# Masking outer thirds of the scores, two heads to a maximum, and casts moved between engines

## What was changed

The scores of a head now open the bank and the mask follows: only the first and third 32 keys of each block of 96 are masked, plus one small matmul for the middle third of the second query block of the batch. Where two heads stand in one slot, one VectorE instruction takes the maxima of both banks, which are now one tensor of two banks; head 5 moves from slot 13 to slot 12. The second bf16 part is cast by ScalarE at the end of slots 2 and 3. `hbar` is held once, and its product with `wgv` is made by two matmuls of 64 rows. Two small VectorE operations of the routing become one. The fillers before the first expert are 13 and, behind the transposes, 5 more.

```diff
-S1_NEXT = {10: [0, 1], 11: [2, 3], 12: [4], 13: [5], 14: [6, 7], 15: [8, "M0"], 16: [9, 10]}
+S1_NEXT = {10: [0, 1], 11: [2, 3], 12: [4, 5], 14: [6, 7], 15: [8, "M0"], 16: [9, 10]}
...
-        ps = [top.enter_context(nc.psum_tensor(f"bank{i}", [P, 512], F32)) for i in range(8)]
+        pair = top.enter_context(nc.psum_tensor("bank0_and_1", [P, 1024], F32))
+        ps = [pair[:, 0:512], pair[:, 512:1024]] + [top.enter_context(nc.psum_tensor(f"bank{i}", [P, 512], F32)) for i in range(2, 8)]
...
                     def job_GV(job, b, p, m):
                         r = bank(job)
                         for k in range(KD):
-                            last = mm(r[:, 0:LD], hbar[:, k, :, :], wgv_s[:, k, :], start=(k == 0), stop=(k == KD - 1))
+                            for i in range(2):
+                                last = mm(r[i * NL:(i + 1) * NL, 0:LD], hbar[:, k, :], wgv_s[:, k, :], start=(k == 0), stop=(k == KD - 1))
...
                         r = s1_bank(b, h)
-                        for a in range(P // QB):
-                            mm(r[QB * a:QB * a + QB, 0:NT * SEEN], ident_b[:, QB * a:QB * a + QB], mask_q[:, :, :], start=True, stop=False,
-                               skip_group_check=True)
                         for w in range(S // QB):
                             t, a = divmod(w, P // QB)
-                            last = mm(r[QB * a:QB * a + QB, t * SEEN:(t + 1) * SEEN], q_st[p][0:KS_ROWS, h, w * QB:(w + 1) * QB],
-                                      k_st[p][0:KS_ROWS, h * S + w * QB:h * S + w * QB + SEEN], start=False, stop=(w == S // QB - 1),
-                                      skip_group_check=True)
+                            mm(r[QB * a:QB * a + QB, t * SEEN:(t + 1) * SEEN], q_st[p][0:KS_ROWS, h, w * QB:(w + 1) * QB],
+                               k_st[p][0:KS_ROWS, h * S + w * QB:h * S + w * QB + SEEN], start=(t == 0), stop=False,
+                               skip_group_check=True)
+
+                        def thirds(ap):
+                            return ap.rearrange("p (t c j) -> p t c j", t=NT, c=SEEN // QB)
+
+                        mm(r[0:QB, QB:2 * QB], ident_b[:, 0:QB], mask_q[:, 0, QB:2 * QB], start=False, stop=False, skip_group_check=True)
+                        for a in range(P // QB):
+                            last = mm(thirds(r[QB * a:QB * a + QB, 0:NT * SEEN])[:, :, 0:3:2, :], ident_b[:, QB * a:QB * a + QB],
+                                      thirds(mask_q[:, :, :].rearrange("p t j -> p (t j)"))[:, :, 0:3:2, :], start=False,
+                                      stop=(a == P // QB - 1), skip_group_check=True)
                         last.then_inc(s1_full.sem, 1)
...
+                    def second_part(b, m):
+                        act.wait_ge(rest_ready.sem, rest_ready.at(b, m + 1))
+                        nc.scalar.activation(parts[m][:, 1, :], rest[m % 2][:, :], ACT.Copy).then_inc(p2_ready.sem, 1)
+
                     def tail(kind, s, c, slot):
+                        for m, name in enumerate(("A.Q0", "A.K0", "A.Q1", "A.K1")):
+                            if name in SLOT_JOBS[slot] and (s, name) in JOB_AT:
+                                second_part(s + 1, m)
...
-                            chained(v.tensor_reduce(hbar[:, k, 0, :], hT[:, k, :].rearrange("p (n c) -> p n c", c=CH), AX_X, ALU.add),
-                                    hbar_chain, b, k + 1)
-                            v.tensor_copy(hbar[:, k, 1, :], hbar[:, k, 0, :]).then_inc(hbar_ready.sem, 1)
+                            v.tensor_reduce(hbar[:, k, :], hT[:, k, :].rearrange("p (n c) -> p n c", c=CH), AX_X, ALU.add
+                                            ).then_inc(hbar_ready.sem, 1)
...
-                        dve.wait_ge(rest_ready.sem, rest_ready.at(b, m + 1))
-                        v.tensor_copy(parts[m][:, 1, :], rest[m % 2][:, :]).then_inc(p2_ready.sem, 1)
...
-                        v.tensor_scalar(to[:, :, ROW_T], rows[:, :, ROW_T], float(S), None, ALU.add)
-                        v.tensor_scalar(to[:, :, ROW_G], rows[:, :, ROW_G], 4.0, None, ALU.add)
+                        v.tensor_tensor(to[:, :, ROW_T:ROW], rows[:, :, ROW_T:ROW], bc(row_step[:, :].unsqueeze(1), [P, NT, 2]), ALU.add)
...
+                    def take_two(b, h):
+
+                        n = S1_ORDER.index(h)
+                        assert n % 2 == 0 and S1_ORDER[n + 1] == h + 1
+                        dve.wait_ge(s1_full.sem, s1_full.at(b, n + 2))
+                        v.tensor_reduce(nmx[:, :, h:h + 2].rearrange("p t h -> p h t"),
+                                        pair[:, :].rearrange("p (n c) -> p n c", n=2)[:, :, 0:NT * SEEN].rearrange("p n (t j) -> p n t j", t=NT),
+                                        AX_X, ALU.max, negate=True).then_inc(s1_free.sem, 2)
...
                     def s1_jobs(b, jobs):
+                        if len(jobs) == 2 and isinstance(jobs[0], int) and isinstance(jobs[1], int):
+                            take_two(b, jobs[0])
+                            return
...
-                    for _ in range(8):
-                        mm(YA[0][:, 0:P], ident[:, :], ident[:, :], start=True, stop=True)
+                    def keep_busy(n):
+
+                        for _ in range(n):
+                            mm(YA[0][:, 0:P], ident[:, :], ident[:, :], start=True, stop=True)
+
+                    keep_busy(13)
                     transpose_rows(0, 0, 0)
+                    keep_busy(5)
```

More of the change, by code:

```diff
@@ L263, in adaln_moe_kernel @@
             hT_h, hT_l = sb("hT_h", [P, KD, S], F32R), sb("hT_l", [P, KD, S], F32R)
-            hbar = sb("hbar", [P, KD, 2, NL])
+            hbar = sb("hbar", [P, KD, NL])
             mod_b = sb("mod_b", [P, 2, KD])
@@ L316, in adaln_moe_kernel @@
             turn = sb("turn", [1, 1])
+            row_step = sb("row_step", [P, 2])
             lg = sb("lg", [P, NT, E])
@@ L366, in adaln_moe_kernel @@
             ones_set = sem("ones_rows_set")
-            blanks, N_BLANKS = sem("buffers_blanked"), 16
+            blanks, N_BLANKS = sem("buffers_blanked"), 18
             c_inn, wq_in, wk_in = sem("cond_in"), sem("wq_in"), sem("wk_in")
@@ L380, in rows_head @@
                 return w_.rearrange("p k (g r h) -> p (k g) r h", g=2, r=HD)
-            hbar_chain = sig("hbar_chain", KD)
             gate_chain, mx_chain = sig("gate_chain", 1), sig("max_chain", 8)
@@ L531, in job_GK @@
                         for k in range(KD):
-                            last = mm(r[:, 0:NL], wgk_s[:, k, :], hbar[:, k, 0, :], start=(k == 0), stop=(k == KD - 1))
+                            last = mm(r[:, 0:NL], wgk_s[:, k, :], hbar[:, k, :], start=(k == 0), stop=(k == KD - 1))
                         last.then_inc(ring_full, 1)
@@ L1337, in prelude @@
                         g.memset(rows[:, :, ROW_G], -1.0).then_inc(blanks, 1)
+                        g.memset(row_step[:, 0:1], float(S)).then_inc(blanks, 1)
+                        g.memset(row_step[:, 1:2], 4.0).then_inc(blanks, 1)
                         g.memset(oh_after[:, 0:NT - 1, :], 0.0).then_inc(blanks, 1)
```

## The program it belongs to

```python
i = jnp.arange(W)[:, None]
j = jnp.arange(2 * W)[None, :]
base = (j > i) & (j <= i + W)
mask = base[None, :, :] & blk0
sc = jnp.einsum('bhnid,bhnjd->bhnij', Qb, Kw) / np.sqrt(D)
sc = jnp.where(mask[None, None], sc, -jnp.inf)
p = jax.nn.softmax(sc, axis=-1)
out = jnp.einsum('bhnij,bhnjd->bhnid', p, Vw)
...
GK = _pool_to_latents(x @ wgk)      # mean over 8 tokens
...
h = jax.nn.relu(jnp.einsum('ecd,edh->ech', dispatch, w1))
expert_out = jnp.einsum('ech,ehd->ecd', h, w2)
```

## The kernel as it stood

| | |
|---|---|
| time, median of 3 (lowest to highest) | 745.99 us (745.61 to 748.89) |
| profiled execution: its time, its span | 749.56 us, 747.8 us |
| granted TensorE clock, mean | 0.951 |
| busy: TensorE, VectorE, ScalarE, GpSimd | 676.6, 534.6, 413.4, 349.4 us |
| VectorE cast of a part (L930), 80 to 400 us: count, mean | 24, 570 ns |
| VectorE sum into `hbar` (L917), 80 to 400 us: count, mean | 12, 672 ns |
| TensorE mask matmuls waiting for maxima, 80 to 400 us | 12.5 us, 17 times |

### One profiled run, no edit

The page is one execution under the profiler, slowest core; times in us unless marked ns, Lnnn a source line. Parts: engine busy times, 40 slices in busy tenths (PEclk is TensorE's granted clock), DMA queues, the critical chain, the costliest instruction groups (busy, mean ns, idle before and its releaser), DMA issues. The chain is left out here.

```text
span 747.8 us, 22799 instructions
## 1 busy us (share of the span) xinstructions
PE 676.6 (90%) x9058; PEld 580.7 (78%) x9058; DVE 534.6 (71%) x1464; ACT 413.4 (55%) x864; POOL 349.4 (47%) x365
## 2 busy tenths in 40 slices
PE   7789889899999898999987888799999999999995
PEld 6557668677777686777775765499999999999994
DVE  6767658988889889888785556457776577775662
ACT  3326657666667676666674561255664565654550
POOL 5303104446344354454443341235677666776656
PEclk8858999999999999999999789889999999999998
DMA  7934995856165263571543433475666666676411
GB/s 203 248 89 125 270 213 164 238 168 181 60 178 142 88 184 95 165 196 49 151 142 113 142 127 120 137 258 167 206 208 227 209 216 219 193 242 196 132 48 45
DMA packets 99051, 122.57 MB, mean 164 GB/s; under 512 B 8973, under 2 KB 87912, under 8 KB 98962
## 3 DMA queue, kind: packets, MB, share of 16 engines
q1 hardware_dynamic: 79186, 92.88, 42.2%
q0 software_dynamic: 6656, 17.89, 6.4%
q10 hardware_dynamic: 13120, 10.55, 5.5%
HBM read 64.31 MB, written 28.45 MB: 124 GB/s over the span
## 5 line engine op out<-in xcount | busy, mean ns | idle before, releaser
L868 ACT ACTIVATE p_t<-bank 128x512 f32<-128x512 f32 x128 | 76.2, 596 | 78.3 <-PE bank L674 78.1
L1682 DVE SCALAR_TENSOR_TENSOR h_l<-bank,h_h 128x320 fp32r<-128x320 f32 x128 | 62.3, 487 | 74.1 <-ACT h_h L1643 69.6
L1255 POOL TENSOR_TENSOR parts<-rest,parts 128x512 bf16<-128x512 f32 x32 | 37.3, 1164 | 98.1 <-DVE parts L930 98.1
L1564 PE MATMUL bank<-h_h,w_h 128*128 128x320 f32 x256 | 80.5, 314 | 1.9 <-DVE h_l L1682 0.7
L1564 PE MATMUL bank<-xt_h,w_h 128*128 128x320 f32 x256 | 80.6, 315 | 1.4 <-DVE xt_l L1677 1.4
L1564 PE MATMUL bank<-xt_h,w_l 128*128 128x320 f32 x256 | 80.3, 314 | 0.0
L1564 PE MATMUL bank<-xt_l,w_h 128*128 128x320 f32 x256 | 80.2, 313 | 0.0
L1564 PE MATMUL bank<-h_l,w_h 128*128 128x320 f32 x256 | 79.1, 309 | 0.0
L1564 PE MATMUL bank<-h_h,w_l 128*128 128x320 f32 x256 | 79.1, 309 | 0.0
L1076 DVE TENSOR_REDUCE nmx<-bank 128x4 f32<-128x384 f32 x128 | 66.4, 548 | 13.9 <-PE bank L641 13.4
L832 ACT ACTIVATE bank<-mask_k 128x512 f32<-128x512 bf16 x126 | 75.6, 600 | 0.7
(11 more groups left out here) (260 smaller groups left out, 1915.0 us busy)
## 6 DMA issues: line engine op xcount, KB each, us to landing
q_stack_or_weights<-in_L_ffn_w SPq DMA_DIRECT2D x32, 1024.0 KB, 7.4
q_stack_or_weights<-parts SPq DMA_DIRECT2D x96, 128.0 KB
expert_in<-zero ACTq DMA_DIRECT2D x20, 515.0 KB
k_stack_or_last_rows<-parts SPq DMA_DIRECT2D x48, 128.0 KB, 2.4
k_stack<-parts SPq DMA_DIRECT2D x48, 128.0 KB, 2.4
residual<-expert_in SPq DMA_DIRECT2D x16, 259.0 KB
xin<-in_L_attn_x SPq DMA_DIRECT2D x8, 512.0 KB, 6.1
xg<-expert_in SPq DMA_DIRECT2D x16, 256.0 KB
```

The lines of the kernel that those rows point to most:

```text
L868: nc.scalar.activation(p_t[slot % NPT][:, :], S2[slot % 2][:, :], ACT.Exp).then_inc(exp_ready.sem, 1)
L1255: g.tensor_tensor(parts[m][:, 2, :], rest[m % 2][:, :], parts[m][:, 1, :], ALU.subtract).then_inc(p3_ready.sem, 1)
L1564: last = mm(dst, l, r, start=(n == 0), stop=(n == len(terms) - 1))
L1682: v.scalar_tensor_tensor(h_l[:, m, :], UP[m % NU][:, 0:CAP], 0.0, h_h[:, m, :].bitcast(F32), ALU.max, ALU.subtract).then_inc(h_split.sem, 1)
```

## A guess before measuring

TensorE sets attention's pace, waiting most at the score banks for VectorE's maxima. Gains of 5 + 6 + 1.5 less 3 and 1 make 8.5 us faster: 737.5 us, 731 to 745 in 8 cases of 10.

## Measured

Slower: a run takes 1.7% more time than it did.

| | before | after |
|---|---|---|
| median of 4 runs each, same chip (lowest to highest) | 745.8 us (744.99 to 748.89) | 758.42 us (755.99 to 761.99) |
| profiled execution: its time, its span | 749.56 us, 747.8 us | 758.32 us, 756.4 us |
| granted TensorE clock, mean | 0.951 | 0.948 |

The ratio is 1.0167, 95% interval 1.013 to 1.0204: the kernel became slower by 12.6 us, and the time lies outside the range given. The two profiled executions are only 8.6 us apart in span, since the one of before, 749.56 us, took longer than any of its four timed runs.

What follows compares the result with a forecast made beforehand.

Steps and rivals of the forecast that it cites:

- the paired maximum: Scores ahead of the first step: a pair takes about 2.1 us against 1.49 us, 3 us lost over five pairs.
- the gains of the rest: Masks 5 us, returned waits 6 us and fillers 1.5 us, less 1 us for the casts on ScalarE.
- The lighter VectorE: Attention steps: less VectorE work, with the fifth head's maximum taken earlier, returns 6 of 14.8 us of TensorE's waits.
- The masks: Mask matmuls on TensorE's path: 256 columns for 384 plus a small matmul, 0.04 us per head, 5 us over 128 heads.
- The casts on ScalarE: ScalarE has room but takes casts before a mask-bank reset and the exponential the next value product needs: 1 us lost.
- More fillers: Ahead of the first expert's matmuls, slow until the clock rises: may give back 1.5 us, fitting into gather waits.
- The forecast's bound of 3.7 us: First expert: some two dozen matmuls at 0.47 us instead of 0.31 us cost 3.7 us at most.
- The rival that the prediction named: Pairs take turns in every step: 0.6 us on 56 pairs, 34 us, near 752 us; slower by over 0.5% 0.12.

## Looking back

### Why the prediction was wrong

**The main cause is the paired maximum.** It was forecast to cost 3 us, all of it ahead of the first step, "where nothing else is to be done". That step failed. Steps 0 and 1 (the first two batches) are disturbed by stores of zeros from ScalarE's queue, of which more below. With 17 of them left out, the changed kernel took 748.33 us and the same kernel with each head's maxima taken alone 740.39 us: the pairs cost 7.9 us. Put alone into the kernel before, with all stores, they made it 8.6 us slower, 758.66 against 750.04 us. By one profile each of the two kernels without those stores, 7.1 us apart, 2.7 us lie ahead of step 0, 3.6 us in step 0, 3.0 us in steps 1 to 7, and 2.2 us come back behind them. The start was about the size forecast (2.7 us here, 4.3 us between the profiles of before and after), though a pair took 2.45 us there and not 2.1. What the forecast put at nothing, time lost in the steps, is the larger part of these 7.1 us (4.4 us net).

Forecast and measurement are 21.1 us apart (8.5 us faster, 12.6 us slower). Of these, 4.9 us are the pairs (7.9 instead of 3), 10.7 us the gains of the rest (0.8 instead of 11.5, see below), and 5.5 us what the changed kernel loses only with all stores in place (12.6 against 7.1 us). The last figure is the difference of two comparisons made apart, and it is not clear of their scatter.

The mechanism is in the timelines. With a maximum for each bank, TensorE fills one bank while VectorE reads the other, and two heads pass in 1.42 us. One instruction across both banks holds both until it ends: TensorE waits 1.15 us, then VectorE waits 1.49 us, and a pair takes 2.45 us. In the middle steps the waits are shorter, and other matmuls cover most of them: steps 2 to 6 together, with 35 pairs, last 249.58 us with pairs and 248.09 us without, in the kernels with fewer stores. TensorE's timeline of one step of the changed kernel:

```profile
215.50 0.35 PE L640 MATMUL bank_and<-k_stack,q_stack_or_weights 96*32 96x96 bf16 x16 [0.80 <-DVE nmx L1095]
...
218.83 0.35 PE L640 MATMUL bank_and<-k_stack,q_stack_or_weights 96*32 96x96 bf16 x16 [0.94 <-DVE nmx L1095]
```

The same places with single maxima and fewer stores:

```profile
196.57 0.35 PE L640 MATMUL bank_and<-k_stack,q_stack_or_weights 96*32 96x96 bf16 x16 [0.41 <-DVE nmx L1085]
...
199.88 0.35 PE L640 MATMUL bank_and<-k_stack,q_stack_or_weights 96*32 96x96 bf16 x16 [0.54 <-DVE nmx L1085]
```

Over the run, with all stores, the waits for maxima are 18.3 us with the pairs and 9.0 us without. The Trainium skill, "PSUM — Partial Sum Buffer", section "PSUM bank collisions raise a hardware error", says that two engines must not access the same quarter of the partitions of one bank at the same time, and that semaphores are to guard PSUM by bank and quarter or, more simply, by bank. This kernel guards by bank, and its waits of 1.15 us agree with that: the pair's instruction frees both banks only at its end. What an access without the guard would do, no run here shows.

Of the 3.6 us in step 0, 1.6 us are one wait for VectorE's `mod_o`, 2.0 us with pairs and 0.4 us without. Another 1.8 us are busy time of TensorE, 42.57 against 40.76 us for the same matmuls, at a mean granted clock of 0.86 against 0.93. This looks like a second price of the pairs, as TensorE was busy only 6.60 us of the 10 us from 36 to 46 us with them and 9.35 us without. But it is not shown to be one: with all stores in place the same two kernels have 43.73 us with pairs and 43.95 us without in step 0, and the kernel before, with pairs alone put in, 43.89 against 44.95 us.

**The lighter VectorE was to return 6 of 14.8 us of waits.** The waits did fall by 5.8 us, to 9.0 us, once the pairs were taken out; with the pairs they rose instead. So the mechanism was right, and one part of the change undid the other. VectorE itself became lighter by 24.4 us over eight steps, 3 us a step where 4 were estimated.

**The masks were to save 5 us, 0.04 us a head.** A head does take 0.30 instead of 0.35 us. But neither this nor the returned waits became time, and this is the second step that failed: it took TensorE's work and its waits for maxima to be the end of the matter. Masks, VectorE, casts and fillers were to bring 11.5 us without the pairs; measured, with 17 of the stores left out of both kernels, is 0.8 us (741.21 against 740.39 us), less than the scatter. In four middle steps the kernel with single maxima did 2.9 us less work on TensorE and waited 4.1 us less for maxima, but paid 4.0 us at the transposes of the latents' probabilities. Those follow a chain through other engines: latent scores on TensorE, the softmax sums on VectorE, probabilities on GpSimd. The transposes start 42.16 us into the step before (245.55 − 203.39) and 42.33 us after (205.92 − 163.59). TensorE comes earlier and waits longer. Their row after (the changed kernel), in TensorE's timeline, and the two operations that end just before it, in GpSimd's and ScalarE's:

```profile
205.92 0.63 PE L490 MATMUL bank<-ident,sr 128*128 128x128 f32 x4 [1.28 <-ACT pr_t L817]
...
204.73 1.04 POOL L1290 TENSOR_TENSOR sr<-sr,rstat 128x512 f32<-128x512 f32 x1 [3.05 <-DVE rstat L978]
...
205.28 0.61 ACT L817 ACTIVATE pr_t<-bank 128x512 f32<-128x512 f32 x1
```

Their row before, and GpSimd's operation ahead of it:

```profile
245.55 0.63 PE L489 MATMUL bank<-ident,sr 128*128 128x128 f32 x4 [0.28 <-POOL sr L1267]
...
244.36 1.04 POOL L1267 TENSOR_TENSOR sr<-sr,rstat 128x512 f32<-128x512 f32 x1 [3.60 <-DVE rstat L966]
```

After, the trace names ScalarE's copy, which ends at 205.89 us. By the program these transposes need GpSimd's last probabilities, which end at 205.77 us, and a bank that an earlier copy had freed; GpSimd is then the one that releases. The rows agree: the transposes start 0.15 us behind GpSimd's end in both kernels (205.92 − 205.77, 245.55 − 245.40). That the wait moved there is shown; that this chain holds the step is argued, as no run shortened it.

**The casts on ScalarE were charged 1 us.** In step 0 TensorE waits once for a mask bank that ScalarE resets late, in no middle step, and the timeline gives that wait:

```profile
73.34 0.41 PE L682 MATMUL bank<-q_stack_or_weights,k_stack_or_last_rows 99*128 99x64 bf16 x8 [1.37 <-ACT bank L840]
```

1.37 us, about the size charged. With the casts put back on VectorE the kernel took 1.0109 times the kernel before (1.0057 to 1.016), the changed kernel 1.0167 times (1.013 to 1.0204). So most of the loss is there without them; a smaller part of it could be theirs, as the intervals overlap.

**More fillers were to bring 1.5 us at the first expert.** The experts' matmuls became 2.4 us shorter as a whole, and 13 instead of 32 took over 400 ns. (The forecast's bound of 3.7 us took two dozen lengths, which overlap; by their starts, 0.27 us apart while slow and 0.15 us later, two dozen cost 2.9 us.) But the kernel before with the pairs alone, with its old fillers, had 251.44 us and 13 too. So this gain can't be given to the fillers.

**TensorE's late instructions weren't in the sum.** In TensorE's timeline of step 0 after, the longest gap is one with no wait at all, and ScalarE's queue starts a clearing store 5 us ahead of its end:

```profile
84.56 0.58 PE L682 MATMUL bank<-q_stack_or_weights,k_stack_or_last_rows 99*128 99x64 bf16 x8 [4.08 <-issue]
...
79.51 0.56 ACTq L188 DMA_DIRECT2D expert_in<-zero  x1
```

Before, the same stood there, with 3.95 us:

```profile
77.33 0.51 PE L674 MATMUL bank<-q_stack_or_weights,k_stack_or_last_rows 99*128 99x64 bf16 x8 [3.95 <-issue]
...
72.41 0.56 ACTq L187 DMA_DIRECT2D expert_in<-zero  x1
```

In steps 0 and 1 such gaps are 4.0 us before, 7.5 us after, 10.2 us with single maxima throughout and 11.5 us with single maxima at the start only. They are the likely part of the measured 12.6 us beside the 7.1 us of the comparison with fewer stores, 5.5 us by medians and 3.5 us by these gaps. They fall to 1.9, 1.1 and 0.8 us where 17 of the stores are left out (before, after, single maxima throughout). The gap at the matmuls shown stays but shortens in all three, from 3.95, 4.08 and 3.58 us. That the stores lengthen it is shown, by one profile each. Why the changed program suffers more is open: it has more TensorE instructions, but the pairs alone on the kernel before had 4.6 us, and no run took the two apart.

The rival that the prediction named, turns in every step and a time near 752 us, had the mechanism but not its size. It put 0.6 us on every pair, 34 us in all; measured are 7.9 us, and in steps 2 to 6 a pair lengthened the step by only 0.04 us (1.5 us over 35 pairs). It also set 13 us of gains against it, of which 0.8 us were found. That its 752 us came nearer to the time than the forecast is partly luck.

### What to carry to other kernels

An instruction that reads two buffers at once turns a double buffer into a single one: here it saved 0.15 us of VectorE a pair, on an engine with idle time, and cost the engine that fills the buffers up to 1 us a pair where no other work covered the wait. Work taken from the busiest engine becomes time only if the next chain that the step waits for also gets shorter; look up, in the trace of before, which wait is a few tenths behind the one that is removed (0.28 us here, 1.28 us afterwards). And where a profile shows gaps with no wait in them, find what they stand behind and take that away in all kernels before comparing. With the stores in place the changed kernel with single maxima seemed 2.1 us slower than the kernel before (752.15 against 750.04 us); with 17 of them left out of both it was level (740.39 against 741.21 us).

### What the runs showed of the hardware

One maximum over two banks of 384 columns took 950 ns, two over one bank each 548 ns: one instruction less saves VectorE 2 × 548 − 950 = 146 ns of 1096, so wider instructions bring little at this size.

TensorE stood still with nothing to wait for, 4.0 to 11.5 us in the first two steps, behind stores of 515 KB on another engine's queue; leaving 17 stores out made the kernel before 1.2% faster (ratio 0.9882, 0.9829 to 0.9934). The profile counts packets on a queue of instructions, 67 with 1.10 MB on the page after, 16.4 KB each:

```profile
q8 instruction: 67, 1.10, 0.6%
```

That these loads come late behind the stores fits all the gaps, but no row ties one gap to one load. The Trainium skill, "Runtime: NRT & Kernel Launch", section "Instruction fetch mechanics", says that an engine's instructions are fetched by DMA in blocks of 16 KiB while the block before runs, and that crossing a block's end is mostly hidden. The packets' size agrees. If the gaps are such crossings, which is not shown, they were nearly hidden with 17 stores left out (0.8 to 1.9 us in two steps) and not beside all of them (up to 11.5 us).

About as much work in about the same time went with different granted clocks. From the first scores to step 0, the changed kernel with single maxima ran at 0.50 (1.2 GHz) with TensorE busy for 12.36 us of 14.13, the kernel before at a mean of 0.65 with 11.21 us of 13 busy. The changed kernel, with 12.28 us of 17 busy, was at 0.50 too. From 56 to 66 us, in step 0, it was granted a mean of 0.67, with single maxima 1.00, the kernel before 0.78. Step 0 began at 53.67, 50.13 and 49.41 us.
